# A graph layer and a mixture of experts: earlier second and third gathers, scatters that wait by expert

**Profiler page.** How to read it: one execution, slowest core, us unless ns; L and a number is a source line. 1 busy time by engine, 2 the same in 40 slices (tenths; PEclk the granted TensorE clock), 3 DMA queues, 4 the chain that set the end, 5 groups by cost and what they waited for, 6 DMA issues and landing times. The chain is left out here.

```text
span 1533.0 us, 30223 instructions
## 1 busy us (share of the span) xinstructions
PE 1361.8 (89%) x7686; PEld 1136.0 (74%) x7687; DVE 1156.1 (75%) x1817; ACT 743.6 (49%) x1177; POOL 489.8 (32%) x554
## 2 busy tenths in 40 slices
PE   6888988878777879889966999999999999999995
PEld 4656656733233339889965899999999999989995
DVE  5489999899999988848876576555565655887882
ACT  3465565255555553422224355444454544666662
POOL 1000000002333410032323555555455455544563
PEclk9999999799999999999976999999999999999998
DMA  4300002041221214233567787767778876899963
GB/s 169 137 17 10 18 9 80 18 177 61 73 94 61 80 39 145 62 105 105 125 180 241 217 221 195 190 164 170 169 190 211 206 183 153 219 265 266 246 144 49
DMA packets 101471, 209.32 MB, mean 137 GB/s; under 512 B 19302, under 2 KB 58470, under 8 KB 101298
## 3 DMA queue, kind: packets, MB, share of 16 engines
q1 hardware_dynamic: 78402, 139.70, 28.0%
q0 software_dynamic: 22240, 66.69, 21.6%
q10 hardware_dynamic: 784, 2.36, 0.4%
HBM read 161.78 MB, written 54.93 MB: 141 GB/s over the span
## 5 line engine op out<-in xcount | busy, mean ns | idle before, releaser
L971 PE MATMUL ps_o<-prob,h_head 128*97 128x512 f32 (+1 forms) x480 | 188.4, 530 | 51.3 <-DVE prob L913 51.3
L2020 POOL DMA_INDIRECT out_nodes<-y,to_index x92 | 156.8, 1704 | 218.5 <-DMA out_nodes<-y,to_index 182.1
L2305 PE MATMUL ps_h<-e_hi,e_xt_hi 128*128 (+1 forms) x546 | 193.8, 355 | 8.5 <-ACT e_xt_hi L2124 4.2
L2290 PE MATMUL ps_y<-e_hi,e_ht_hi 128*128 (+1 forms) x546 | 191.0, 350 | 6.2 <-issue 4.2
L971 PEld LDWEIGHTS ps_o<-prob,h_head 128*97 128x97 f32 x480 | 73.5, 165 | 165.6 <-issue 90.1
L2305 PE MATMUL ps_h<-e_lo,e_xt_hi 128*128 (+1 forms) x546 | 185.6, 340 | 0.0
L2290 PE MATMUL ps_y<-e_hi,e_ht_lo 128*128 (+1 forms) x546 | 183.7, 336 | 0.0
L2290 PE MATMUL ps_y<-e_lo,e_ht_hi 128*128 (+1 forms) x546 | 183.6, 336 | 0.0
L2188 DVE TENSOR_TENSOR e_lo<-raw,e_hi (+1 forms) x189 | 175.8, 953 | 7.0 <-ACT e_hi L2132 6.6
L2141 ACT ACTIVATE y<-ps_y,gate 128x768 f32 (+1 forms) x91 | 82.3, 904 | 174.3 <-PE ps_y L2290 158.1
L805 ACT ACTIVATE score<-score,al_col 128x1250 f32<-128x1250 f32 x80 | 106.0, 1335 | 98.8 <-DVE score L856 98.8
(11 more groups left out here) (334 smaller groups left out, 3070.4 us busy)
## 6 DMA issues: line engine op xcount, KB each, us to landing
raw<-in_ew SPq DMA_DIRECT2D x192, 384.0 KB, 5.8
w_room<-rel_dram SPq DMA_DIRECT2D x14, 640.0 KB, 4.4
b_all<-in_eb SPq DMA_DIRECT2D x32, 192.0 KB, 5.0
al_src<-al_dram SPq DMA_DIRECT2D x1, 5000.0 KB, 14.5
xs<-in_x SPq DMA_DIRECT2D x5, 768.0 KB, 12.6
x_in_t<-in_x SPq DMA_DIRECT2D x10, 384.0 KB, 3.6
out_nodes<-x SPq DMA_DIRECT2D x10, 384.0 KB, 4.1
table<-xf SPq DMA_DIRECT2D x10, 384.0 KB, 2.6
```

Source lines behind the costliest of these rows:

```text
L971: turn = nc.tensor.matmul(ps_o[u][0:C1 + 1, c, 0:WID[c]], h_head[:, u, t, :], prob[:, t % 2, 512 * c:512 * c + WID[c]], start=(t == 0), st ...
L2020: nc.gpsimd.indirect_dma_start(out, bass.IndirectOffsetOnAxis(to_index[:, w:w + 1], 0), y[:, w, :], None, bounds_check=NP - 1, oob_is_err= ...
L2290: last = nc.tensor.matmul(ps_y[:, half, 0:HALF], a, b[:, bass.ds(u, 1), at:at + HALF].rearrange("p o d -> p (o d)"), start=(m == 0), stop= ...
L2305: nc.tensor.matmul(ps_h[:, 0:HID], xt_hi[:, c, :], b[:, bass.ds(e % 2, 1), c * HID:(c + 1) * HID] .rearrange("p o m -> p (o m)"), start=(c ...
```

**Timings so far.**

- time, median of 3 runs: 1536.83 us (1536.44 to 1541.65)
- time of the profiled execution: 1534.71 us
- its span: 1533.0 us
- busy: PE, DVE, ACT, POOL: 1361.8, 1156.1, 743.6, 489.8 us
- first expert's first matmul / last expert's eviction of y: 816.69 us / 1519.5 us
- PE waits at the start of the experts: the second tile's rows, a list's tokens, the third tile's rows: 2.12, 1.27, 0.72 us
- POOL idle ahead of the scatters, ended by an earlier scatter: 182.1 us

**Computes.**

```python
x = x + gnn(layernorm(x), edge_index, ...)          # two attention layers
xf = layernorm(x)
ggates, gidx = topk_gates(xf @ Wg + bg, 2)          # groups
egates, eidx = topk_gates(einsum('nd,gde->nge', xf, We) + be, 4)
combine = gw[:, :, None] * ew                       # node x group x expert
for g in range(4):
    h = gelu(einsum('nd,edm->enm', xf, W1[g]) + b1[g][:, None, :])
    o = einsum('enm,emd->end', h, W2[g]) + b2[g][:, None, :]
    y = y + einsum('end,ne->nd', o, combine[:, g, :])
x = x + y
```

**Patch.** The second gather is issued at the end of `mix_and_route`, once its list is kept, with an index tile and a semaphore of its own. The third is issued ahead of the last two bias additions. For the scatters a row `before_row` is computed in the routing block: for each tile, the number of scatters that are of earlier experts. A scatter then waits for that many, not for all issued ahead of it; scatters of even and odd tiles count on separate semaphores. Several small semaphores are merged into `gating_in` and `filled`. GpSimd's loop gets a register load from `before_row`.

```diff
@@ mix_and_route, gpsimd @@
+                nc.gpsimd.iota(tile_row_i[:, :], [[1, LIST]], base=-1, channel_multiplier=0).then_inc(consts, 1)
...
                 nc.gpsimd.indirect_dma_start(s.landing[:, 0, :], None, s.table.ap(),
                                              bass.IndirectOffsetOnAxis(s.index[:, 0:1], 0),
                                              bounds_check=NP - 1, oob_is_err=False).then_inc(s.gathered, 16)
+                pool.wait_ge(list_kept, 2)
+                nc.gpsimd.tensor_copy(s.index_1[:, :], s.list_i[:, LEAD + 1:LEAD + 2]).then_inc(index_set, 1)
+                pool.wait_ge(index_set, 2)
+                nc.gpsimd.indirect_dma_start(s.landing[:, 1, :], None, s.table.ap(),
+                                             bass.IndirectOffsetOnAxis(s.index_1[:, 0:1], 0),
+                                             bounds_check=NP - 1, oob_is_err=False).then_inc(s.gathered_1, 16)
@@ mix_and_route, vector @@
+                nc.vector.tensor_copy(tile_row[:, :], tile_row_i[:, :])
+                nc.vector.tensor_scalar(any_row[:, :], tile_row_i[0:1, :], 0.0, None, ALU.is_ge)
...
                 then(nc.vector.tensor_scalar(s.starts[:, 0:E], ps_sums[0:1, 0:E], float(LEAD), None, ALU.add))
+                then(nc.vector.tensor_copy(ends[:, :], ps_sums[0:E, 2 * E:2 * E + 1]))
+                nc.vector.tensor_scalar(ended[:, :], tile_row[:, :], ends[:, :], None, ALU.is_ge).then_inc(tiles_made, 1)
...
                 rest_of_weights(2)
+                dve.wait_ge(tiles_summed, 2)
+                nc.vector.tensor_tensor(s.before_row[:, :], ps_sums[0:1, P:P + LIST], any_row[:, :], ALU.add)
@@ mix_and_route, tensor @@
                 pe.wait_ge(tiles_made, 1)
+                nc.tensor.matmul(ps_sums[0:E, 2 * E:2 * E + 1], sum_up[:, 0:E], tiles_b[:, 0:1],
+                                 start=True, stop=False)
+                nc.tensor.matmul(ps_sums[0:E, 2 * E:2 * E + 1], sum_up[:, E:2 * E], tiles_b[:, 0:1],
+                                 start=False, stop=True)
...
                 list_now(1)
+                pe.wait_ge(tiles_made, 2)
+                nc.tensor.matmul(ps_sums[0:1, P:P + LIST], tiles_b[:, 0:1], ended[:, :],
+                                 start=True, stop=True).then_inc(tiles_summed, 1)
@@ run_experts, gpsimd @@
-                def scatter(w):
+                def scatter(w, done):
...
-                                                 compute_op=ALU.add).then_inc(scattered, 16)
+                                                 compute_op=ALU.add).then_inc(done, 16)
+                def load_before(k):
+                    before = pool.value_load(s.before_row[0:1, bass.ds(k, 1)], min_val=0, max_val=LIST)
+                    pool.reg_mov(even_done, 16 * ((before + 1) // 2) + 16)
+                    pool.reg_mov(odd_done, 16 * (before // 2) + 16)
+                def wait_before():
+                    even, odd = pool.snap(even_done), pool.snap(odd_done)
+                    pool.wait_ge(ready, 1)
+                    pool.wait_ge(scattered[0], even)
+                    pool.wait_ge(ready, 1)
+                    pool.wait_ge(scattered[1], odd)
@@ tile(u) @@
-                    pool.reg_mov(free, 16 * k)
-                    pool.reg_mov(landed, 16 * k + 16)
-                    pool.reg_mov(arrived, 16 * k + 48)
+                    pool.reg_mov(free, 16 * (k // 2) + 16)
+                    pool.reg_mov(arrived, 16 * k + 32)
+                    load_before(k)
...
-                    pool.wait_ge(scattered, own)
+                    pool.wait_ge(scattered[u], own)
                     next_to_index(k, u).then_inc(to_set, 1)
...
                     pool.wait_ge(y_made, next_x)
-                    pool.wait_ge(scattered, rest)
-                    scatter(u)
+                    wait_before()
+                    scatter(u, scattered[u])
@@ ahead of the loop @@
                 pool.wait_ge(gathered, 16)
-                next_index(LEAD + 1).then_inc(index_set, 1)
-                pool.wait_ge(index_set, 1)
-                gather(1)
                 keep_gates(0, 0).then_inc(gate_kept, 1)
+                next_index(LEAD + 2).then_inc(index_set, 1)
+                pool.sem_inc(index_set, 1)
+                pool.wait_ge(rows_kept, 1)
+                pool.wait_ge(index_set, 2)
+                gather(0)
+                pool.wait_ge(s.gathered_1, 16)
+                keep_gates(1, 1).then_inc(gate_kept, 1)
                 nc.gpsimd.memset(y[:, 0, :], 0.0).then_inc(first_set, 1)
...
-                add_bias(NT - 2, s.bias_added[0])
-                add_bias(NT - 1, scattered)
-                pool.wait_ge(gathered, 32)
-                keep_gates(1, 1).then_inc(gate_kept, 1)
-                next_index(LEAD + 2).then_inc(index_set, 1)
-                pool.wait_ge(rows_kept, 1)
-                pool.wait_ge(index_set, 2)
-                gather(0)
+                for u in range(2):
+                    add_bias(NT - 2 + u, scattered[u])
@@ after the loop @@
-                pool.wait_ge(scattered, rest)
-                scatter(2)
+                wait_before()
+                scatter(2, last_scattered)
@@ keep_y, scalar @@
-                    act.wait_ge(scattered, 16 * k)
+                    act.wait_ge(scattered[0], 16 * (k // 2) + 16)
+                    act.wait_ge(scattered[1], 16 * ((k + 1) // 2))
```

More of the change, by code:

```diff
@@ L1370, in mix_and_route @@
         over = sb("over", [E, NT])
+        tile_row_i = sb("tile_row_i", [E, LIST], I32)
+        tile_row = sb("tile_row", [E, LIST])
+        any_row = sb("any_row", [1, LIST])
+        ended = sb("ended", [E, LIST], BF16)
+        ends = sb("ends", [E, 1])
         tiles_f = sb("tiles_f", [E, 1])
@@ L1382, in bias_ps @@
             return ps_o[t % 2] if t + LATE <= NT else ps_x
-        wr_in, br_in, b2_in, b_row_in = sem("q_wr_in"), sem("q_br_in"), sem("q_b2_in"), sem("q_b_row_in")
+        gating_in, b_row_in = sem("q_gating_in"), sem("q_b_row_in")
         x_in = [sem("q_xt_in0"), sem("q_xt_in1")]
@@ L1395, in mix_and_route @@
         xf_out = [sem("q_xf_out0"), sem("q_xf_out1")]
-        gates_out, landing_set = sem("q_gates_out"), sem("q_landing_set")
+        gates_out = sem("q_gates_out")
         consts, filled, casts = sem("f_consts"), sem("q_filled"), sem("f_casts")
@@ L1409, in _ @@
                 sp.wait_ge(filled, 2)
-                sp.dma_start(wr[:, :, E:E + G], wg.rearrange("(k p) g -> p k g", p=P)).then_inc(wr_in, 16)
+                sp.dma_start(wr[:, :, E:E + G], wg.rearrange("(k p) g -> p k g", p=P)).then_inc(gating_in, 16)
                 for g in range(G):
                     sp.dma_start(wr[:, :, g * EG:(g + 1) * EG],
-                                 we[g].rearrange("(k p) e -> p k e", p=P)).then_inc(wr_in, 16)
-                sp.dma_start(br[:, 0:E], be.broadcast_to([P, E])).then_inc(br_in, 16)
-                sp.dma_start(br[:, E:E + G], bg.broadcast_to([P, G])).then_inc(br_in, 16)
+                                 we[g].rearrange("(k p) e -> p k e", p=P)).then_inc(gating_in, 16)
+                sp.dma_start(br[:, 0:E], be.broadcast_to([P, E])).then_inc(gating_in, 16)
+                sp.dma_start(br[:, E:E + G], bg.broadcast_to([P, G])).then_inc(gating_in, 16)
                 for part in range(3):
-                    sp.dma_start(b2_raw[part * E:(part + 1) * E, :], b2).then_inc(b2_in, 16)
+                    sp.dma_start(b2_raw[part * E:(part + 1) * E, :], b2).then_inc(gating_in, 16)
                 def store_gates(t):
@@ L1499, in _ @@
                 bias_x(1)
-                pool.wait_ge(consts, 18)
+                pool.wait_ge(consts, 19)
                 for t in range(NT):
@@ L1515, in _ @@
                 pool.wait_ge(gates_out, 16 * NT)
-                pool.wait_ge(landing_set, 2)
+                pool.wait_ge(filled, 5)
                 pool.wait_ge(index_set, 1)
@@ L1555, in _ @@
                 split(1)
-                act.wait_ge(b2_in, 48)
+                act.wait_ge(gating_in, 16 * (6 + G))
                 nc.scalar.activation(b2_t[:, :], b2_raw[:, :], ACT.Copy).then_inc(b2_hi_made, 1)
@@ L1570, in _ @@
                 for u in range(2):
-                    nc.scalar.activation(s.landing[:, u, :], zero_rows[:, :], ACT.Copy).then_inc(landing_set, 1)
+                    nc.scalar.activation(s.landing[:, u, :], zero_rows[:, :], ACT.Copy).then_inc(filled, 1)
                 for piece in range(3):
@@ L1714, in _ @@
                 split(1)
-                dve.wait_ge(consts, 18)
+                dve.wait_ge(consts, 19)
                 nc.vector.tensor_copy(s.lane[:, :], s.column[:, 0:P])
@@ L1727, in _ @@
                                         ALU.subtract).then_inc(b2_lo_made, 1)
-                dve.wait_ge(br_in, 32)
+                dve.wait_ge(gating_in, 16 * (6 + G))
                 normalize(0)
@@ L1795, in route @@
                     else:
-                        pe.wait_ge(wr_in, 16 * (1 + G))
```

(49 more changed lines are left out.)

**Effect.** The kernel needs nearly the same time, 0.33% less.

| | before | after |
|---|---|---|
| median of 22 runs each | 1537.61 us | 1532.92 us |
| lowest to highest | 1533.54 to 1542.71 us | 1530.67 to 1537.88 us |
| ratio, 95% interval | | 0.9967 (0.9957 to 0.9977) |
| profiled execution, its span | 1534.71, 1533.0 us | 1536.70, 1534.8 us |

What follows compares the result with a forecast made beforehand. From 860 us the experts' stage was taken as bound by TensorE. Gains of 5 us (start) and 2 us (scatter waits), less 1 us for added operations, made 6 us, so 1531 us, range 1526 to 1537.

Steps and rivals of the forecast that it cites:

- the earlier gathers: Start of the experts' stage: second gather out at about 810 and third at about 816 us, 5 us of gain taken.
- VectorE's added operations: Routing tail, where TensorE waits for VectorE: the new small operations cost 0.7 to 1 us.
- most of the looser scatter waits buys nothing: Experts' stage from 860 us: TensorE-bound, so looser waits shorten only a few late waits and the end, 2 us gain.
- idle time taken out at the start stays out: Start of the experts' stage: up to 8 us of TensorE's idle time can go, of which 5 was taken.
- The hand-over: Start of the experts' stage: some 3.4 of TensorE's 5.3 us idle in 812 to 826 us is hand-over that stays.
- The clock: Up to about 831 us at its lower level (means 0.62 and 0.81), so time won there may fill with half-speed work.
- The way to the other side: GpSimd's loop: register load and two waits per tile delay its next gather by about 1 us, start gain lost, 1545 us.

**Why the prediction was right, and where its steps failed.**

I predicted 1531 us against 1536.83, a gain of 6 us: 5 from the earlier gathers, 2 from the looser scatter waits, less 1 for VectorE's added operations. Measured were 5.1 us less (3.5 to 6.6), and 6.0 in a second set of runs (3.5 to 8.3). That the sum came so near is partly luck: the waits gave more than I put, the start kept less of its gain, and the added code cost more, by the traces. "The placing" below is the first matmul that puts the nodes into the lists, late in the routing block; times "after the placing" count from it.

**Main cause.** The kernel is faster because of both parts of the change, and neither gives it all. With only the two gathers moved the kernel took 0.9985 of before (2.3 us less), with only the scatters' waits loosened 0.9991 (1.4 less, not clear of zero), with both 0.9961 beside them (6.0 less). These times do not tell which part is the larger. What the traces place is the part of the waits: from the 54th to the 90th tile the changed kernel needs 276.2 and 277.0 us where three traces of before need 279.6, 279.6 and 280.7; with the waits alone it is 277.6, with the gathers alone 280.5 once a tile that took 1.9 us longer at a lower clock is taken out. What the start and the routing block do to the total is less well placed. In the traces the lead of the start is 0.4 us at the 54th tile and the routing block costs 1.7 us, so that from the block's start to the end 2.4 us are won; where the rest of the measured 5.1 comes from is open.

**The waits: the step "most of the looser scatter waits buys nothing" failed.** I argued from ScalarE, whose eviction of y waited for a scatter only 16.0 us in all, and put 2 us. From the 54th to the 90th tile they gave 3.4 us, and the end gave 0.4. I had looked at the wrong waiter. GpSimd works in order: while it stands ahead of a scatter it doesn't keep the gates of a tile that landed, and VectorE may not copy that tile's rows before the gates are kept. VectorE works in order too, so its bias addition comes late, then the gelu, then TensorE. The same stretch from the 54th to the 90th y, before:

```profile
POOL out_nodes L2020 <- DMA out_nodes<-y,to_index: 69.8, 26, 4.2
```

```profile
ACT h_act L2154 <- DVE h_in L2204: 60.6, 31, 4.1
```

```profile
PE ps_h L2305 <- issue: 4.0, 5, 1.3
PE ps_h L2305 <- ACT e_xt_hi L2124: 2.6, 4, 0.7
PE ps_ht L2334 <- ACT h_act L2154: 2.0, 3, 1.0
PE ps_y L2290 <- issue: 0.9, 2, 0.5
```

and after:

```profile
POOL out_nodes L2045 <- DMA out_nodes<-y,to_index: 21.4, 13, 2.4
```

```profile
ACT h_act L2195 <- DVE h_in L2245: 43.5, 27, 3.1
```

```profile
PE ps_h L2346 <- issue: 2.7, 7, 0.7
PE ps_h L2346 <- ACT e_xt_hi L2164: 2.7, 4, 0.7
PE ps_ht L2375 <- ACT h_act L2195: 1.4, 3, 0.5
```

GpSimd stands 48 us less ahead of its scatters for earlier ones (22 us of that came back as waits with no cause in the profile, "issue", which grew from 10.4 to 32.0), VectorE 17 us less for the gates (30.6 to 13.9), ScalarE 17 us less for VectorE, TensorE 2.7 us less (9.5 to 6.8). Only the last counts. It is 2.7 of the 3.4 us, and small since TensorE sets the pace: where experts have more tiles and VectorE has slack, up to the 54th tile, the same relief gave nothing, as I had said. ScalarE's own waits for a scatter grew from 7.2 to 31.6 us in the same stretch: it now arrives at that wait earlier, ahead of what it must wait for. Had these waits been on the path, the kernel would be slower. That the freer GpSimd carries it is borne out by the two halves: VectorE's wait for gates is 13.8 us with the waits alone and 31.4 with the gathers alone, and only the first has the late gain. The steps between are read from waits; no run undid one of them.

**The start: nearly right at the second tile, gone by the tenth.** I took 5 us for the earlier gathers. Set on the times of before, the changed kernel issued them at 811.3 and 817.8 us, where I had put 810 and 816. With the second gather at the head of the experts' block the second tile's y came 3.8 us earlier than the mean of before; with the 0.7 us that VectorE's added operations cost (the first matmul of the experts at 19.9 against 19.3 us with the waits alone) that makes 4.5. But at the tenth tile 0.7 us of the 3.8 was left. The step that failed is that idle time taken out at the start stays out. Four things were missing:

- *The hand-over.* I took it to stay as it was. In the changed kernel the second gather is GpSimd's last instruction in the routing block and ends 1.1 us before VectorE's last one; GpSimd's next instruction then starts 3.5 us after that gather, and all others wait: 2.53 and 2.64 us against 0.49. With that gather moved behind the barrier the wait was 0.48 us and the kernel took 0.9963 of before, the same as the changed kernel beside it (0.9961). So the change paid 2.0 us to issue one gather 3.7 us sooner, and by the second tile's y it won 2.8 us, not 3.8. What GpSimd does in that time no row names but "POOLq", its sequencer. The Trainium skill, "Runtime: NRT & Kernel Launch", section "Instruction fetch mechanics", says that a taken branch to code outside the window held by the engine must fetch it first. The trace agrees with the order of things and has no row that shows the fetch. Before, GpSimd ended its last instruction 8.7 us ahead of its next one, so whatever it does there could pass unseen.
- *The clock.* I had the clock at its lower level up to 831 us, and did not expect it to fall again. In both traces of the changed kernel it fell once more 54 to 64 us after the placing (0.83), after idle times of 0.64, 0.44 and 1.48 us, and the third tile's y came 12.1 and 12.4 us after the second's; in three traces of before it stayed at 1.00 and they were 9.0 to 10.5 us apart. In these traces 2.3 of the 2.8 us were lost in that interval. The first trace of before has idle times of much the same size there, 0.71, 0.19 and 1.48 us. The clock fell there with the gathers alone and with the waits alone too, and not (1.00) with the second gather behind the barrier, although TensorE idled 0.64, 0.64 and 1.48 us there; so no one part of the change brings it, and what sets it is open.
- *The rows of later tiles.* The fall of the clock is not all: with the second gather behind the barrier it stayed at 1.00 up to the tenth tile, and still the lead was 2.9 us at the third tile and 0.7 at the tenth. The rows of a later tile were asked for 2.5 us earlier than in before and landed 0.5 us earlier, while the DMA engines were busy (a share of 0.95 to 1.06 in these stretches, before and after), and TensorE waited 0.48 and 0.59 us more. So in that trace the lead was lost though the clock did not fall. That the busy DMA engines held the rows back is likely, and no run shows it.
- *The routing block ahead of the placing.* I put 1 us for the added operations, all of it in the routing tail. There they cost 0.7. But from TensorE's last matmul ahead of the routing block to the placing the changed kernel needs 146.75 and 146.80 us and three traces of before 145.04, 145.04 and 145.06: TensorE waits 0.38 us longer for the block's first operands, and then the clock is at its lower level for about 6.2 of 14 us and not 3.4. With the waits alone it is 146.35, with the second gather behind the barrier 146.84 and with the gathers alone 144.75, so this 1.7 us belongs to the code around the scatters' waits (the new tables, the small operations, the merged semaphores); no run separates these. The added code cost 2.4 us, not 1.

By these traces the start is worth nothing (0.4 us at the 54th tile). By the times it is worth something: the gathers alone took 0.9985 of before, and taking the earlier gathers away from the changed kernel costs it 0.9961 against 0.9991. The traced executions of the changed kernel took 1536.70 and 1535.54 us, its medians are 1532.92 and 1534.97. Of its 22 first runs, the six with a mean granted clock of 0.961 or more took 1531.00 to 1532.42 us and the four with 0.956 took 1536.91 to 1537.88. A mean over the whole span does not say where the clock was low, so whether the start keeps its gain in those six is not shown.

**The way to the other side did not come.** I had feared that the register load and the two more waits per tile would make GpSimd's gathers late. GpSimd waits 89.1 us for "issue" ahead of its scatters now (17.3 before), which may hold that added work; but from the 10th to the 54th y the changed kernel takes 323.7 and 323.5 us and before 323.4, 323.7 and 325.7.

**The separate semaphores** for even and odd scatters come with letting two scatters be in flight at once. The Trainium skill, "DMA: Bandwidth & Descriptors", section "Why a DMA increments its semaphore by 16 and not by 1", warns that with two transfers on one semaphore the count of the first can be filled by the second. No run here shows it.

**What to carry to other kernels.**

An in-order engine that waits for one thing holds back everything behind that wait: before calling a wait harmless, ask what else the engine would have done, and who waits for that. Don't read it from the waiter named in the change; here that one's waits grew more than fivefold in the faster kernel, from 16.0 to 91.5 us. And keep the end of a block free for the engine that has to jump first: work put there to start early can cost the hand-over much of what it wins; issued first behind the barrier it came to the same total. A lead at the start is worth only what is left of it some tiles later. Last, count from a mark ahead of every part of the change, small helpers included, and take more than one trace of both kernels, when the gain is smaller than what executions differ by.

**What the runs showed of the hardware that I had not expected.**

- The same code, up to TensorE's last matmul ahead of the routing block, needed 652.4, 652.8 and 654.0 us in three executions of the kernel before and 654.0 and 655.6 us in two of the changed one.
- The granted clock of TensorE fell to its lower level after idle times of 0.64, 0.44 and 1.48 us, and one such fall (a mean of 0.83 over 10 us) went with some 2 us lost. With idle times of 0.71, 0.19 and 1.48 us, and in another kernel of 0.64, 0.64 and 1.48 us, it did not fall.
- A hand-over between blocks took 0.48 to 0.49 us after VectorE's last operation when GpSimd had been at the end for long, 1.39 us with the gathers alone, where its gather ended 2.3 us before VectorE's last operation, and 2.53 and 2.64 us where it ended 1.1 us before.
